# A spectral convolution on one core: the output stores move from the POOL queue to SP, behind each step's loads

## What was changed

The store of a tile and its wait for POOL's add leave POOL's program. SP asks for the store of tile t - 2 at the end of step t, behind that step's loads; the stores of the last two tiles and the closing waits follow the loop.

```diff
@@ sync @@
+            def store(t):
+                sp.wait_ge(r_add, t + 1)
+                n = ROWS * (t % TILES)
+                sp.dma_start(out[t // TILES, :, n:n + ROWS, :], res[:, t % RS, :, :]).then_inc(stored[t % RS], 16)
...
                     for at in (s, s + 1):
                         if at in AT_LOAD:
                             load_piece(p + 2, *AT_LOAD[at])
+                if t >= 2:
+                    store(t - 2)
+            for t in range(TOTAL - 2, TOTAL):
+                store(t)
+            for s in range(RS):
+                sp.wait_ge(stored[s], 16 * (TOTAL // RS))
@@ gpsimd @@
                 nc.gpsimd.tensor_tensor(v, v, zs[:, t % ZS, :, :], ALU.add).then_inc(r_add, 1)
-                pool.wait_ge(r_add, t + 1)
-                n = ROWS * (t % TILES)
-                pool.dma_start(out[t // TILES, :, n:n + ROWS, :], v).then_inc(stored[t % RS], 16)
-            for s in range(RS):
-                pool.wait_ge(stored[s], 16 * (TOTAL // RS))
```

## What the kernel has to compute

```python
xf = fftshift(fft2(x, norm='ortho'))
mag = abs(xf).mean(axis=1)
center = mag[:, h0:h0 + 7, w0:w0 + 7].reshape(B, 49)
params = relu(center @ w1 + b1) @ w2 + b2
kern = aniso_kernels(params)              # (B, 7, 7)
filt = conv(concat([xf.real, xf.imag], axis=1), kern)   # zero padding
rr = einsum('bchw,oc->bohw', filt_real, wr)
ii = einsum('bchw,oc->bohw', filt_imag, wr)
return ifft2(ifftshift(complex(rr, ii)), norm='ortho').real + x
```

## Where the time went without the edit

| what | value |
| --- | --- |
| time, median of 3 runs | 1807.76 us (1802.95 to 1810.79) |
| profiled execution: time; span of the core | 1813.7 us; 1811.9 us |
| busy: PE, DVE, POOL, ACT | 1698.7 (94%), 1041.2 (57%), 751.0 (41%), 594.5 us (33%) |
| chain that ended last, by engine | PE 83%, DMA 6%, DVE 3%, POOL 3%, issue 2%, ACT 2%, SPq 1% |
| loads (q1): share of 16 engines | 404.99 MB, 63.5% |
| stores (q0): share of 16 engines | 134.23 MB, 18.9% |
| rate over the span; highest of 40 slices | 299 GB/s; 388 GB/s |
| POOL add (L401), x256 | 604.0 us, mean 2359 ns |
| POOL store issue (L404), x256 | 146.8 us, mean 574 ns |
| idle of POOL before its adds | 972.1 us, of it 969.2 for DVE (L963) |

### Its profile

One profiled execution on the slowest core, in us unless ns is written; L12 is line 12 of the kernel. 1 busy time (PEld: TensorE's weight loads), 2 busy tenths in 40 slices (PEclk: granted clock), 3 DMA queues, 4 the chain that ended last, 5 costly groups with the idle time before them and its releaser, 6 DMA issues.

```text
span 1811.9 us, 35860 instructions
## 1 busy us (share of the span) xinstructions
PE 1698.7 (94%) x14658; PEld 1235.1 (68%) x14658; DVE 1041.2 (57%) x2205; ACT 594.5 (33%) x1017; POOL 751.0 (41%) x516
## 2 busy tenths in 40 slices
PE   4778999999999999999999999999999999999995
PEld 1346766776677767777667776777767777777774
DVE  0045776446854577445774467644685458755552
ACT  1323333333333332433224333243323332232221
POOL 0002443534344433445334443444434444455555
PEclk8989999999999998999999999999989999999998
DMA  9984988988888888988989888888888867778863
GB/s 366 388 316 151 329 310 314 323 295 307 295 325 305 310 318 307 343 291 308 319 315 332 304 323 299 321 309 308 322 301 324 297 246 248 244 277 300 312 233 117
DMA packets 149580, 541.51 MB, mean 299 GB/s; under 512 B 17394, under 2 KB 17657, under 8 KB 149418
## 3 DMA queue, kind: packets, MB, share of 16 engines
q1 hardware_dynamic: 112554, 404.99, 63.5%
q0 software_dynamic: 36864, 134.23, 18.9%
HBM read 404.94 MB, written 134.22 MB: 298 GB/s over the span
## 4 chain that ended last, share of the span: by engine, by line
PE 83%; DMA 6%; DVE 3%; POOL 3%; issue 2%; ACT 2%; SPq 1%; DVEq 0%; POOLq 0%
PE ps L463 46%; PE ps L492 8%; PE ps L513 7%; PE ps L480 6%; PE ps L423 5%; DMA xn<-in_xn 3%; POOL res L401 2%; PE ps L562 2%; DMA out<-res 2%; DVE zs L963 1%; PE ps L618 1%; PE ps L450 1%; SPq L349 1%; DMA res<-in_xn 1%; DVE gd L938 1%
## 5 line engine op out<-in xcount | busy, mean ns | idle before, releaser
L401 POOL TENSOR_TENSOR res<-res,zs 128x1024 f32<-128x1024 f32 x256 | 604.0, 2359 | 972.1 <-DVE zs L963 969.2
L463 PE MATMUL ps<-wrt_sb,xc 128*128 128x256 f32 x4096 | 980.8, 389 | 0.0
L463 PEld LDWEIGHTS ps<-wrt_sb,xc 128*128 128x128 f32 x4096 | 765.2, 193 | 167.6 <-issue 67.3
L963 DVE SCALAR_TENSOR_TENSOR zs<-zs,wt,ps 128x256 f32<-128x256 f32 x1024 | 412.5, 475 | 263.7 <-PE ps L492 263.7
L665 ACT ACTIVATE zs<-ps 128x512 f32<-128x512 f32 x512 | 305.6, 597 | 707.4 <-PE ps L463 706.3
L976 DVE TENSOR_TENSOR res<-res,ps 128x512 f32<-128x512 f32 x512 | 317.4, 682 | 362.3 <-PE ps L513 301.9
L492 PE MATMUL ps<-dsb,expand_sb 8*128 8x256 f32 x2048 | 150.9, 409 | 32.6 <-issue 30.9
L404 POOL DMA_DIRECT2D out<-res x256 | 146.8, 574 | 80.8 <-POOL res L401 71.6
L513 PEld LDWEIGHTS ps<-comb_sb,turned 32*128 32x128 f32 x4096 | 125.8, 186 | 44.3 <-issue 44.0
L513 PE MATMUL ps<-comb_sb,turned 32*128 32x128 f32 x4096 | 150.2, 283 | 2.1 <-DVE res L976 2.1
L492 PEld LDWEIGHTS ps<-dsb,expand_sb 8*128 8x128 f32 x2048 | 95.9, 187 | 78.5 <-issue 73.7
(11 more groups left out here) (123 smaller groups left out, 718.2 us busy)
## 6 DMA issues: line engine op xcount, KB each, us to landing
xc<-in_xc SPq DMA_DIRECT2D x256, 512.0 KB, 5.3
res<-in_xm SPq DMA_DIRECT2D x256, 512.0 KB, 4.8
out<-res POOLq DMA_DIRECT2D x256, 512.0 KB, 5.1
xn<-in_xn SPq DMA_DIRECT2D x224, 512.0 KB, 7.0
res<-in_xn SPq DMA_DIRECT2D x32, 512.0 KB, 14.2
fold_sb<-in_fold SPq DMA_DIRECT2D x1, 448.0 KB
spread_m_sb<-in_spread_m SPq DMA_DIRECT2D x1, 448.0 KB
comb_sb<-in_comb SPq DMA_DIRECT2D x1, 256.0 KB
```

The lines of the kernel that those rows point to most:

```text
L401: nc.gpsimd.tensor_tensor(v, v, zs[:, t % ZS, :, :], ALU.add).then_inc(r_add, 1)
L463: last = mm(ps[:, pair, C * i:C * (i + 1)], xc[:, t % XS, h, P * n:P * (n + 1)], wrt_sb[:, h, :], start=(h == 0), stop=(h == CH - 1))
L963: stt(v, v, wt[:, b % 2, n:n + 1], ps[:, 2 + j, C * e:C * (e + 1)], ALU.mult, ALU.add).then_inc(y_set, 1)
```

## Expected

The prediction took TensorE as the pace before and SP's closed loop of loads and store afterwards: 1808 + 190 + 40 = 2038 us at most, lowered to 1990 us for loads landing sooner, range 1835 to 2080 us.

## On the chip

New time over old: 1.231, so slower.

The changed kernel takes 2221.91 us (2214.2 to 2231.2) against 1805.36 us before: a ratio of 1.231, 95% interval 1.224 to 1.238, so 416.6 us slower. The profiled execution spans 2229.4 us.

The account below looks back on a forecast made before the run.

Parts of the forecast that it names:

- closed loop: On SP: a step's store goes behind its loads, and the next step's first load waits until that store has landed.
- The DMA engines run dry once a step: In each SP step: all transfers drain before the next are issued, leaving the DMA engines without work.
- The loop takes about 7.6 us: SP's step with front loads: about 7.6 us against 6.6 us, costing 1.0 us in 192 steps.
- the store's own term: Within the loop's length: the store behind the last load adds one transfer, about 1.35 us.
- the 2038 us: The sum at most, 1808 + 190 + 40 us, before sooner-landing loads return a part, giving 1990 us.
- The late steps: Late stretch without front loads: 6.2 us a step against 5.6 us, in 64 steps.
- POOL's 0.57 us of store issue: Store issue taken off POOL each step; POOL idles more than it works, so none lies on the path.
- The other side: Stores land in 4 us, the loop fits 6.6 us, TensorE stays the bound: 1800 us; chances 0.08 faster, 0.16 within 0.5%.

## Looking back

### Why the prediction was right in its direction and short in its size

The prediction said 1990 us (1835 to 2080) and slower; measured were 2221.91 us. The mechanism was right; the length of one step was too small.

- *A step of SP becomes a closed loop: three loads and a store are issued, all drain, and only then does the next step begin.* Right, and it is the main cause of the 416.6 us. In the changed kernel SP waited 782.1 us of 1000 for the store just issued, 116 times. With that wait taken away, the stores in the same place on the same queue (reading a constant table, so the output was not the result), the kernel took 1777.62 us.
- *The DMA engines run dry once a step.* Right: in one step their share is 0.00 for a whole microsecond (1022.5 to 1023.5 us), and it falls from 0.87 to 0.74 between 400 and 1400 us, and the rate from 313 to 244 GB/s. With the store issued ahead of the two other loads, which gives the engines work during the wait, the share was 0.91 and the time 1788.2 us.
- *The loop takes about 7.6 us.* This term was too small, and it is the step that failed. The sum took 6.7 us, the `xn` load's landing in the kernel before, added 1.35 for the store behind it, and took the same 1.35 off because POOL's store no longer competes. In the changed kernel the last load is issued 0.85 us after the first and lands after 6.1 us, and the store adds 1.3 us (issued 0.5 us behind that load, it lands after 6.9). So the store's own term was right, but the last load landed only 0.6 us sooner, where 1.35 had been taken off. That makes 8.2 us by medians. The mean step is 8.6 us: 1.8 us for the four issues, 6.7 us of SP's mean wait for the store and 0.1 us of other waits. So the stores land after 7.2 us in the mean (6.9 in the median, 9.5 at most), and a sum of medians has no term for the slow ones. The loop exceeds the forecast by 1.0 us, which doubles its price over the 6.6 to 6.7 us a step of the kernel before.
- *Loads that land sooner in the emptier queue return a part of the 2038 us.* This was the reason to go from 2038 down to 1990 us, and it took off a second time what the 1.35 us had taken off already. The residual load did land sooner (3.8 us in place of 5.0), but the one landing that counts was that of the store behind three loads: never under 5.7 us in that stretch, 6.9 in the median.
- *The late steps, without the front loads: 6.2 us in place of 5.6.* Too small in the same way: 43 stores between 1850 and 2150 us are 7.0 us a step; before, 43 steps between 1450 and 1700 us are 5.8. A late step costs 1.2 us more, not 0.6.
- *POOL's 0.57 us of store issue lies on no path.* Nothing contradicts it: when POOL asked for the stores again, only behind SP's loads, the kernel took 2179.41 us, 1.9% less than with SP asking. That run also shows that the queue of the store hardly matters here: on POOL's own queue, issued behind the three loads, it landed after 6.3 us.
- *The other side: stores land in 4 us and the loop fits inside 6.6 us.* It needed a store with little ahead of it, and behind three loads it landed after 6.9 us. With SP's order changed to residual load, store, other loads, the store landed after 5.1 us in the median, 2.6 at the least, the steps were 6.6 us, and the kernel took 1788.2 us.

The sum with measured steps: (8.6 - 6.7) us for the 184 steps with front loads that lie behind the first 200 us (8 of the 192 lie within), 350 us; (7.0 - 5.8) us for 51 late steps, 61 us (the last 13 steps load no residual tile). Together 411 of the 416.6 us.

Why the kernel before did not pay this, although its residual load waited for a store too: there POOL asked for one store at 1007.15 and for the next at 1010.41 us, while SP was still held until 1011.82 by the first. The second store was under way before the first had landed, and the second residual load went at 1014.20. SP's waits for stores came to 590.3 us of 1000 in that kernel too, but POOL asked for each store when its add was done, whatever SP waited for. In the changed kernel the next store cannot be asked for until the last one has landed.

The granted clock fell from 0.98 to 0.88 in 400 to 1400 us, and that too goes with the waits: with the wait taken away, or with the store right behind the residual load, it was 0.99 in the same stretch. Behind a pause of 16.46 us, 16 matmuls of L498 took 2.09 us where the kernel before needs 1.15: of the two levels, 1.2 GHz and 2.4 GHz, the lower. TensorE's busy time is 96 us longer for the same matmuls (1794.8 against 1698.7 us). How much of that reaches the end no run isolates; SP waited for TensorE only 6.8 us of the 1000, so SP's loop set the pace there and not TensorE.

Two statements bear on the queues and the wait. The Trainium skill, page "DMA: Bandwidth & Descriptors", section "Issuing engines are not separate DMA queues": transfers asked for by several engines run on the same 16 DMA engines and interleave, so another issuing engine saves only issue time. The traces agree: 8.4 us a step with the stores on POOL's queue behind the loads, 8.6 on SP's. The Trainium skill, page "DMA: Bandwidth & Descriptors", section "Anatomy of one DMA — SWDGE (gpsimd) path": a semaphore wait is held by the issuing sequencer, and the DMA engines just consume their queues. The traces agree: SP waited for stores 782.1 us of 1000, and the DMA share was 0.74, so they went on with what had been issued.

What stays open: with SP's stores and a short wait or none, the kernel took 1.1 and 1.7% less than before, a difference under 2%, with both intervals below 1. DVE's waits for residual loads between 400 and 1400 us fell from 39.9 us to 13.4 and 4.3 us, which fits, and POOL without its store issue may have a part in it; no run isolated either.

### What to carry to other kernels

When an engine that issues in order is to ask for a store and later waits for that store's landing, count the whole loop: the transfers issued ahead of the store, its landing, and what is left in flight meanwhile. Issue such a store ahead of the loads that do not wait for its landing: here the same four transfers in another order took 1788 in place of 2222 us. An estimate of the loop should start from landings under the new order, and from means where waits add up; here the last load landed 0.6 us sooner without the competing store, not by that store's 1.35 us.

### What the runs showed of the hardware

Four transfers of 512 KB issued within 1.8 us from SP, after the last landing of the step before, landed 3.8, 4.7, 6.1 and 6.9 us after their own issue (medians). A store behind three such loads landed hardly sooner from a queue of its own (6.3 us after its issue) than from theirs (6.9 us, issued some 0.5 us earlier). With every issue of the step waiting for the last landing, the four moved 244 GB/s; with the store ahead of two loads, 320 GB/s on the same queue.
